# A routed two-layer network with adapters: the up product 512 columns wide in one bank, with the order of the prologue and of the end changed

### Which function is being tuned?

```python
# x (4, 256, 256); itok picks one of 8 adapters of rank 16 for each batch
h = einsum('btd,od->bto', x, W) + scaling * (x @ A_b.T) @ B_b.T
logits = h @ gate_w.T + gate_b            # 1024 tokens, 8 experts
top_vals, top_idx = top_k(logits, 2); routing = softmax(top_vals)
for e in range(8):
    u = h @ w1[e].T + b1[e]               # 512 columns
    glu, lin = u[:, 0::2], u[:, 1::2]
    y = glu * sigmoid(1.702 * glu) * (lin + 1.0)
    ye = y @ w2[e].T + b2[e]
    out += ye * (sum of routing where top_idx == e)[:, None]
return x + out
```

### What was edited?

- The up product writes 512 columns of one bank in 6 matmuls; before, it wrote 256 columns into each of two banks in 12. One semaphore (`s_up`) replaces two, so `gelu(i)` waits for the whole product.
- The weights of batches 0 and 1 are made first, and token blocks 0 to 3 are projected at once, with the logits as 8 further columns (264 wide). Then follow the logits of blocks 4 to 7, the other four weights, the projection of block 4, the ranks and the rest. Stores of `h` are issued earlier, and ACT's splits are spread between copies and stores.
- The loads of the weights of experts 5, 6 and 7, and of x, are queued only when all of `h` is stored.
- `up(i)` waits for the `w_lo` of its tile's own expert (a register, from `low_wait`), and no longer for expert i's.
- TensorE is given 9 products of 512 columns (two bf16 tiles of ones) at the start, behind the last copy of `h`, and behind the stores of `h`. Before, it had 32 products of 128 columns at the start alone.
- Of the eight additions of low pairs, DVE makes three before the last tile's `gate`, and five behind the loop.

```diff
-WARM = 32
+WARM = 9
@@ buffers
+        w_eff = sb("w_eff", [P, BATCH * KH, H + E])
+        gate_eff = w_eff[:].rearrange("p (b k) c -> p k b c", k=KH)[:, :, :, H:H + E]
-        ps_up = [up_banks[i][:, :, 0:I] for i in range(2)]
+        ps_up = [up_banks[i][:, 0].rearrange("p (v c) -> p v c", v=2) for i in range(2)]
@@ sync
-            for e in range(4, E):
+            load_weights(4)
+            sp.wait_ge(s_hstored, 16 * BATCH)
+            for e in range(5, E):
                 load_weights(e)
@@ scalar
-            copy_w(0)
-            copy_w(1)
-            split_high(2)
-            for n in range(2, BATCH * KH):
-                copy_w(n)
-            for j in range(JT):
-                ... (copy_h, a store after every second, four splits)
+            def copy_and_store_h(b):
+                for j in range(b * JB, (b + 1) * JB):
+                    copy_h(j)
+                    if j < (b + 1) * JB - 1:
+                        split_high(1)
+                act.wait_ge(s_hcopied, j + 1)
+                act.dma_start(by_token(h_rows[b * SEQ:(b + 1) * SEQ]), ...).then_inc(s_hstored, 16)
+                if b < BATCH - 1:
+                    split_high(1)
+            for n in range(4):
+                copy_w(n)
+            copy_and_store_h(0)
+            copy_and_store_h(1)
+            for n in range(4, BATCH * KH):
+                copy_w(n)
+                if n % 2:
                     split_high(1)
+            copy_and_store_h(2)
+            copy_and_store_h(3)
...
-                act.wait_ge(s_upglu, i + 1)
+                act.wait_ge(s_up, i + 1)
@@ vector
+            dve.tensor_scalar(low_wait[:], expert_of[:], PIECES, PIECES, ALU.mult, ALU.add).then_inc(s_lowwait, 1)
...
                 if s == TILES - 1:
-                    for j in range(JT):
-                        ...
-                        add_pairs(0, j, s_lowsum)
+                    add_low(range(3))
                 if live(s):
                     gate(s)
...
+            add_low(range(3, JT))
             for j in range(JT):
@@ tensor
-            effective_w(0)
-            effective_w(1)
+            for n in range(4):
+                effective_w(n)
             pe.wait_ge(s_geff, 2)
-            for j in range(JT):
+            for j in range(GROUP):
+                project(j, H + E)
+            for j in range(GROUP, JT - 1):
                 logits_of(j)
...
-            for n in range(2, BATCH * KH):
+            for n in range(4, BATCH * KH):
                 effective_w(n)
+            project(GROUP, H)
             ranks()
...
+            pe.wait_ge(s_hcopied, JT)
+            warm(WARM)
+            pe.wait_ge(s_hstored, 16 * BATCH)
+            warm(WARM)
...
             def up(i):
-                if i < E:
-                    pe.wait_ge(s_wlo, PIECES * (i + 1))
+                if i <= E:
+                    pe.wait_ge(s_wlo, low_waits[i] if i < E else PIECES * E)
                 pe.wait_ge(s_seed, i + 1)
                 pe.wait_ge(s_hTlo, i + 1)
-                for v, done in ((0, s_upglu), (1, s_uplin)):
-                    three_pass(ps_up[i % 2][:, v], hT_hi[:, i % 2], hT_lo[:, i % 2], e_of[i] * WC + v * I, 2 * I,
-                               False).then_inc(done, 1)
+                three_pass(up_banks[i % 2][:, 0], hT_hi[:, i % 2], hT_lo[:, i % 2], e_of[i] * WC, 2 * I,
+                           False).then_inc(s_up, 1)
```

More of the change, by code:

```diff
@@ L111, in build @@
         gate_scaled = sb("gate_scaled", [P, BATCH, E])
-        gate_eff = sb("gate_eff", [P, KH, BATCH, E])
         b_scaled = sb("b_scaled", [P, BATCH, H])
-        w_eff = sb("w_eff", [P, BATCH * KH, H])
+        w_eff = sb("w_eff", [P, BATCH * KH, H + E])
+        logit_raw = sb("logit_raw", [P, JT // 2, E])
         logits = sb("logits", [P, JT, E])
@@ L145, in build @@
         expert_of = sb("expert_of", [1, TILES], I32)
+        low_wait = sb("low_wait", [1, TILES], I32)
         ring_i = sb("ring_i", [1, 2 * SCATTERS], I32)
@@ L158, in build @@
         yT_lo = sb("yT_lo", [P, 2, I], F32R)
-        glu, y = w_eff[:, 0:2], w_eff[:, 2:4]
+        glu, y = w_eff[:, 0:2, 0:I], w_eff[:, 2:4, 0:I]
+        gate_eff = w_eff[:].rearrange("p (b k) c -> p k b c", k=KH)[:, :, :, H:H + E]
         xT_sb = big[:, 0:JT * H].rearrange("p (b k s) -> p b k s", b=BATCH, k=KH)
@@ L179, in build @@
         GROUP = JT // 2
-        ps_logit = [bank[3 + g][:, 0:GROUP * E].rearrange("p (j e) -> p j e", e=E) for g in range(2)]
-        ps_w = [bank[n][:, 0:H] for n in (5, 6, 7, 0, 5, 6, 7, 0)]
-        ps_h = [bank[(1, 2, 0)[j % 3]][:, 0:H] for j in range(JT)]
+        ps_logit = bank[4][:, 0:GROUP * E].rearrange("p (j e) -> p j e", e=E)
+        ps_w = [bank[n][:, 0:H] for n in (5, 6, 7, 3, 5, 6, 7, 3)]
+        ps_h = [bank[(1, 2, 0)[j % 3]][:, 0:H + E] for j in range(JT)]
         ps_rank = bank[3][:, 0:JT * E]
@@ L185, in build @@
         ps_idx = bank[0][:, 0:TILES]
-        ps_warm = bank[1][:, 0:P]
+        ps_warm = bank[1][:]
         ps_pT = bank[0][0:BR, :]
@@ L202, in build @@
             sem("b_gate_done"), sem("gate_scaled_made"), sem("gate_eff_done"), sem("gate_eff_made"))
-        s_logit = sem("logits_done")
+        s_logit, s_lograw = sem("logits_done"), sem("logits_copied")
         s_bscaled, s_weffdone, s_weff = sem("b_scaled_made"), sem("w_eff_done"), sem("w_eff_copied")
@@ L212, in build @@
         s_rowidx, s_pairidx = sem("row_idx_made"), sem("pair_idx_made")
-        s_expert, s_ring = sem("expert_of_made"), sem("ring_wait_made")
+        s_lowwait, s_expert, s_ring = sem("low_wait_made"), sem("expert_of_made"), sem("ring_wait_made")
         s_whi, s_whi_pool = sem("w_hi_made"), sem("w_hi_made_pool")
@@ L218, in build @@
         s_hT, s_hThi, s_hTlo = sem("hT_done"), sem("hT_hi_made"), sem("hT_lo_made")
-        s_upglu, s_uplin, s_glu, s_y = sem("up_glu_done"), sem("up_lin_done"), sem("glu_made"), sem("y_made")
+        s_up, s_glu, s_y = sem("up_done"), sem("glu_made"), sem("y_made")
         s_yT, s_yThi, s_yTlo = sem("yT_done"), sem("yT_hi_made"), sem("yT_lo_made")
@@ L385, in copy_w @@
                 act.wait_ge(s_weffdone, n + 1)
-                act.copy(w_eff[:, n], ps_w[n]).then_inc(s_weff, 1)
+                act.copy(w_eff[:, n, 0:H], ps_w[n]).then_inc(s_weff, 1)
             def copy_h(j):
                 act.wait_ge(s_hdone, j + 1)
-                act.copy(h_sb[:, j], ps_h[j]).then_inc(s_hcopied, 1)
+                if j < GROUP:
+                    act.copy(logit_raw[:, j], ps_h[j][:, H:H + E]).then_inc(s_lograw, 1)
+                act.copy(h_sb[:, j], ps_h[j][:, 0:H]).then_inc(s_hcopied, 1)
             act.wait_ge(s_gdone, 2)
-            act.copy(gate_eff[:, 1].rearrange("p b e -> p (b e)"), ps_gate[1]).then_inc(s_geff, 1)
+            act.copy(gate_eff[:, 1], ps_gate[1].rearrange("p (b e) -> p b e", e=E)).then_inc(s_geff, 1)
             act.wait_ge(s_b2, 16)
             act.copy(b2_parts[:], b2_sb[:]).then_inc(s_b2parts, 1)
-            copy_w(0)
-            copy_w(1)
-            split_high(2)
-            for n in range(2, BATCH * KH):
-                copy_w(n)
-            for j in range(JT):
[L402 to L408, removed]
+            def copy_and_store_h(b):
[4 more added lines that the diff above has]
+                act.wait_ge(s_hcopied, j + 1)
+                act.dma_start(by_token(h_rows[b * SEQ:(b + 1) * SEQ]),
+                              h_sb[:, b * JB:(b + 1) * JB].unsqueeze(1)).then_inc(s_hstored, 16)
+                if b < BATCH - 1:
+                    split_high(1)
+            for n in range(4):
+                copy_w(n)
+            copy_and_store_h(0)
[3 more added lines that the diff above has]
+                if n % 2:
                     split_high(1)
+            copy_and_store_h(2)
+            copy_and_store_h(3)
             act.wait_ge(s_gap, 2)
@@ L426, in hT_high @@
                 if i >= 2:
-                    act.wait_ge(s_uplin, i - 1)
+                    act.wait_ge(s_up, i - 1)
                 act.copy(hT_hi[:, i % 2], ps_hT).then_inc(s_hThi, 1)
             def gelu(i):
-                act.wait_ge(s_upglu, i + 1)
+                act.wait_ge(s_up, i + 1)
                 if i >= 2:
@@ L507, in _ @@
             dve.wait_ge(s_gdone, 1)
-            dve.tensor_copy(gate_eff[:, 0].rearrange("p b e -> p (b e)"), ps_gate[0]).then_inc(s_geff, 1)
+            dve.tensor_copy(gate_eff[:, 0], ps_gate[0].rearrange("p (b e) -> p b e", e=E)).then_inc(s_geff, 1)
             dve.wait_ge(s_b2parts, 1)
@@ L518, in choose @@
                 js, ns = slice(g * GROUP, (g + 1) * GROUP), slice(g * GROUP * TOPK, (g + 1) * GROUP * TOPK)
-                dve.wait_ge(s_logit, g + 1)
-                route(dve.tensor_tensor(logits[:, js], ps_logit[g],
+                if g == 0:
+                    dve.wait_ge(s_lograw, GROUP)
+                else:
+                    dve.wait_ge(s_logit, 1)
```

(64 more changed lines are left out.)

### Where does the old version spend its time?

One profiled execution on the slowest core, in us unless ns is written; L12 is line 12 of the kernel. 1 busy time (PEld: TensorE's weight loads), 2 busy tenths in 40 slices (PEclk: granted clock), 3 DMA queues, 4 the chain that ended last, 5 costly groups with the idle time before them and its releaser, 6 DMA issues.

```text
span 117.4 us, 2534 instructions
## 1 busy us (share of the span) xinstructions
PE 90.1 (77%) x702; PEld 84.7 (72%) x702; DVE 66.1 (56%) x206; ACT 64.0 (55%) x158; POOL 55.9 (48%) x74
## 2 busy tenths in 40 slices
PE   6999999980002798999979999999999999925000
PEld 6899878860000788899869999999999999924000
DVE  0355818929910259989875836636654445596500
ACT  4040644769950236678657876776777787611100
POOL 7600006000027889777777776777663333440400
PEclk9999589999555579999999999999999999998555
DMA  3899999999953313123332433233431215867820
GB/s 105 230 358 426 421 453 405 402 417 417 405 206 89 89 50 92 53 92 99 106 102 89 117 109 95 92 114 94 102 89 56 95 45 138 314 198 244 315 91 0
DMA packets 7340, 21.77 MB, mean 185 GB/s; under 512 B 1248, under 2 KB 1472, under 8 KB 7200
## 3 DMA queue, kind: packets, MB, share of 16 engines
q1 hardware_dynamic: 4240, 14.16, 32.0%
q0 software_dynamic: 2256, 6.16, 17.2%
q10 hardware_dynamic: 832, 1.29, 3.0%
HBM read 16.50 MB, written 5.11 MB: 184 GB/s over the span
## 4 chain that ended last, share of the span: by engine, by line
PE 68%; DMA 12%; DVE 7%; issue 3%; ACT 2%; POOL 1%; POOLq 0%; DVEq 0%
PE up_banks L766 26%; PE bank L766 14%; PE bank L669 8%; DMA h_rows<-big 7%; PE bank L759 5%; PE bank L785 4%; DMA pack_sb<-in_pack 3%; PE up_banks L703 3%; DVE base L627 3%; DVE w_lo L490 3%; DMA rows<-h_rows,row_idx 2%; PE up_banks L669 2%; PE up_banks L701 1%; PE bank L703 1%; POOL pair_rows L343 1%
## 5 line engine op out<-in xcount | busy, mean ns | idle before, releaser
L343 POOL DMA_INDIRECT pair_rows<-rows,pair_idx x23 | 23.9, 1040 | 20.2 <-ACT rows L444 15.6
L335 POOL DMA_INDIRECT rows<-h_rows,row_idx x23 | 22.7, 988 | 20.8 <-DMA h_rows<-big 14.4
L766 PE MATMUL up_banks<-w_hi,hT_hi 128*128 x92 | 28.4, 309 | 0.8 <-DVE w_lo L490 0.7
L766 PE MATMUL up_banks<-w_hi,hT_lo 128*128 x92 | 26.2, 285 | 0.0
L766 PE MATMUL up_banks<-w_lo,hT_hi 128*128 x92 | 26.2, 285 | 0.0
L759 PE MATMUL bank<-ident,rows 128*128 128x128 f32 x46 | 9.6, 292 | 12.5 <-DMA rows<-h_rows,row_idx 11.5
L766 PEld LDWEIGHTS up_banks<-w_hi,hT_hi 128*128 128x128 f32 x92 | 17.9, 194 | 1.4 <-issue 1.3
L766 PEld LDWEIGHTS up_banks<-w_lo,hT_hi 128*128 128x128 f32 x92 | 17.9, 195 | 0.0
L766 PEld LDWEIGHTS up_banks<-w_hi,hT_lo 128*128 128x128 f32 x92 | 17.9, 194 | 0.0
L624 DVE TENSOR_TENSOR yT_lo<-bank,yT_hi 128x256 fp32r<-128x256 f32 x23 | 9.6, 419 | 12.2 <-ACT yT_hi L440 12.1
L490 DVE TENSOR_TENSOR w_lo<-w_raw,w_hi 128x512 fp32r<-128x512 f32 x24 | 16.0, 718 | 0.0
(11 more groups left out here) (128 smaller groups left out, 157.9 us busy)
## 6 DMA issues: line engine op xcount, KB each, us to landing
w_raw<-in_w SPq DMA_DIRECT2D x8, 768.0 KB, 16.1
b_all<-in_b SPq DMA_DIRECT2D x1, 2048.0 KB, 17.4
big<-in_xT SPq DMA_DIRECT2D x4, 256.0 KB, 7.4
base<-in_x SPq DMA_DIRECT2D x1, 1024.0 KB, 27.1
h_rows<-big ACTq DMA_DIRECT2D x4, 256.0 KB, 7.4
big<-pair_rows SPq DMA_DIRECT2D x2, 512.0 KB, 4.5
big<-pair_rows SPq DMA_DIRECT2D x4, 256.0 KB, 3.7
out<-base SPq DMA_DIRECT2D x4, 256.0 KB, 2.1
```

The costliest lines, as they stand in the source:

```text
L335: pool.indirect_dma_start(rows[:, i], None, h_rows[:, :], bass.IndirectOffsetOnAxis(ap=row_idx[:, i:i + 1], axis=0)).then_inc(s_gather[i], 16)
L343: pool.indirect_dma_start(pairs[:, :], bass.IndirectOffsetOnAxis(ap=pair_idx[:, i:i + 1], axis=0), rows[:, i], None).then_inc(s_scatter[i ...
L766: last = pe.matmul(dst, lhsT[:, cut], which[:, bass.ds(weight + k * stride, I)], start=start and k == 0 and n == 0, stop=k == KH - 1 and n ...
```

### How fast was the old version?

| what | value |
|---|---|
| time, median of 3 runs | 119.58 us (119.14 to 125.25) |
| profiled execution: its own time / span of its trace | 119.18 us / 117.4 us |
| PE, PEld busy | 90.1 us (77%), 84.7 us (72%) |
| DVE, ACT, POOL busy | 66.1, 64.0, 55.9 us |
| share of the chain that ended last: PE / DMA / DVE | 68% / 12% / 7% |
| of it: PE L766 on the up banks / store of `h_rows` / DVE adds L627 / DVE `w_lo` L490 | 26% / 7% / 3% / 3% |
| ACT bias copy L421; ACT activation L434; DVE gate L617 | 589; 386; 422 ns each |
| DVE `w_lo` L490, ACT `w_hi` L381 | 718; 614 ns each |

### What was expected?

The prologue up to the first gather, the 23 tiles and the last tile with its additions set the end. 4.8 + 1.5 + 1.1 + 2.1 - 1.8 = 7.7 us off 119.58 gave 111.9 us, range 109.0 to 115.2.

### Did it help?

Change in run time: +4.1%.

| what | before | after |
|---|---|---|
| time, median | 121.39 us (119.14 to 125.25, 5 runs) | 124.38 us (123.70 to 125.68, 5 runs) |
| ratio after / before | | 1.041, 95% interval 1.030 to 1.052 |
| profiled execution: its own time / span | 119.18 / 117.4 us | 123.70 / 122.0 us |
| PE, PEld busy | 90.1, 84.7 us | 95.5, 74.0 us |
| PE starts the transposes of the first tile | 37.35 us | 39.25 us |

The kernel became 4% slower, where 111.9 us were forecast.

A forecast was written before the change was run, and what follows sets the result against it.

The forecast's parts named there:

- The prologue: Stretch up to the first gather: store of h lands before the pair list, list sets the gather near 28.8; 4.8 us won.
- Its first half: In the prologue: the last store of h shrinks from 7.63 to about 2.1 us and lands before the pair list.
- The warm products: Before the first tile: first up product goes from 2.57 us at half clock to 1.41; with its transposes, 1.5 us won.
- The tiles: The 23 tiles: activation behind the whole product takes 1.05 us against PE's 0.93 of other work; 0.08 us lost each, 1.8 in all.
- the wide product: In each tile's up product: perhaps 0.07 us of 1.41 saved in instruction overhead.
- The exact w_lo wait: Around tile 8: waiting for the tile's own expert removes a stall of about 1.1 us.
- The end: Last tile with its additions: five of eight additions leave the last gate's way, 5/8 of 3.29 us; 2.1 us won.
- The other side: About 118 us: ACT's wait for late load costs 5 us, tiles stall 0.15 us each; chance 0.05 within 2%, 0.01 slower.

### Why was the prediction wrong?

**The main cause.** The kernel became slower chiefly since the first gather came to stand behind DVE's splits and behind the held-back loads: it took 10.60 us instead of 2.79, a loss of 7.8 us where the faster store had won 5.9. On top came the activation's wait for the whole up product, 2.8 us; a register load in each early step, 2.6 us; and 0.9 us more in the early tiles through the late loads. These 14.1 us stand against 9.5 us won: 5.9 on the way to the gather, 1.2 in the early tiles, nearly all of it by the exact wait for `w_lo`, and 2.4 at the end. The span grew by the difference, 4.6 us.

- **The prologue, predicted 4.8 us won.** Its first half held: the store of h went from 7.63 to 4.04 us, not to the 2.1 supposed, the pair list was ready at 27.2 us and not at 28.8, and the first gather could start 5.9 us earlier (27.7 us against 33.6). The failed step is an unspoken one: that the gather behind it stays at its 2.79 us. It took 10.60. POOL's instruction alone took 5.06 us instead of 0.97, beside DVE's splits of weights from 27.2 to 32.7 us; before, the late store had kept the gather clear of those splits. The rest, 5.54 us instead of 1.82, passed behind 3.3 MB of loads released at that moment. Moving only DVE's splits behind the gather brought POOL's instruction to 0.97 us; moving the loads away too, in the kernel with the product in halves, brought the landing to 2.78 us. So 7.8 us were lost where 5.9 were won. Both parts stood in the profile before: DVE's splits are the next thing in its order behind the pair list, and the loads had to go somewhere.
- **The warm products, predicted 1.5 us won: nothing.** The first up product took 2.94 us, against 2.57. The clock row shows why: PE stood idle up to the gather's landing at 39.1 us, and the granted clock fell to about half for slices 13 to 15. The products ahead of this gap of 9.4 us didn't keep the clock up.
- **The tiles, predicted 1.8 us lost by the wait for y, 0.08 us a tile.** The mechanism was right, its size too small. A late tile went from 2.56 to 2.82 us, +0.26. The prediction credited the wide product with 0.07 us; where the stall is filled it takes 1.38 us against 1.41, so 0.03. With the product alone in halves again, the tiles took 2.8 us less and the time fell by about 3.2 us. The kernel before, with only its activation made to wait for both halves, took 125.05 us in its lowest run, 4.9% more than the lower runs of before, at 2.85 us a tile.
- **The exact w_lo wait, predicted 1.1 us won.** The stall at tile 8 went, but the register loads of that wait cost more: tiles 3 to 7 took about 3.04 us against 2.55. With loads and product as before, the changed kernel took 116.85 and 117.20 us in its lower runs; with the registers also loaded ahead of the tiles it took 114.30 in the median, 4.7% less than the kernel before, and its first tiles, up to the tenth transposes of y, took 2.6 us less (30.41 against 32.99). The kernel before took 31.63 us for the same tiles, 1.2 more; from the third transposes of y to the tenth, a stretch that holds its stall, it took 19.64 us against 18.53, so the exact wait won the 1.1 us predicted. No run has this wait alone.
- **The end, predicted 2.1 us won.** It held: the last tile's stretch shrank by 1.9 us, and the part behind it by 0.5.
- **The other side.** The prediction priced it at 118 us, with ACT waiting for expert 5's weights. ACT did wait 3.89 us for them, but was ready at 34.7 us, before the gather had landed: the same late loads did their harm through the gather.

The Trainium skill, in SBUF — State Buffer, "Who interferes with whom", has a VectorE instruction with two SBUF inputs contend with a GpSimd instruction that reads SBUF. The splits read two SBUF tensors and the gather reads its row numbers there; for the first gather the trace agrees, with 5.06 us against 0.97. The same section infers that such an instruction does not hold up the writing of descriptors. The later gathers agree with that, at 1.14 and 0.95 us beside nine splits; the first gather was held up in six traces, and there the measurement decides.

What is left open: why only the first gather waits for all of the splits, whether it is its reads or its writes that wait, and why a register load on PE's queue costs up to 0.4 us of a step in which PE has 2.5 us of products.

### What carries over to other kernels?

When a wait in front of a gather is shortened, look at what runs on the other engines at the new time: here the first POOL gather, put beside a row of two-input VectorE operations, waited for all of them (later gathers beside the same operations did not), and loads that were moved out of the store's way are then in the gather's. Before two halves are merged into one wide instruction, add up what the consumer of the first half did meanwhile: here PE had 0.93 us of other work for a chain that takes 1.04 us in the changed kernel, from PE's start on that work (95.71 us in a late tile) to the end of the gate (96.75), and the instructions of twice the width saved 0.03 us a tile. Registers that a loop waits on are best loaded before it, in one go, while the engine waits anyway.

### What did the runs show of the hardware?

- The instruction of the first gather on POOL took 0.97 or 0.98 us clear of DVE's float32 splits, and ended 0.85 to 0.87 us behind the last of the nine when it was issued beside them, wherever it began: 5.93, 5.48, 5.06, 2.25, 1.84 and 1.75 us long in six kernels. Later gathers did get in between: two issued beside nine splits took 1.14 and 0.95 us.
- Nine splits of DVE took 5.55 us beside POOL's gathers alone and 8.47 us beside gathers and casts: the two that met a row of POOL's 128x512 casts took 1.64 and 2.58 us, the other seven 0.68 to 0.74.
- Six matmuls of 512 columns took 1.38 us and twelve of 256 took 1.41 us, without a stall. After one, the two transposes showed 0.44 us on the chain instead of 0.22, and the product 1.45 us instead of 1.38: 0.29 us in all.
- A 128-row gather issued beside 3.3 MB of loads from another queue landed in 6.59 us instead of 2.78, at 35.25 us, while the last of the loads, x, was issued at 29.1 us and took 12.7: the gather was slowed by them, and not put behind them all.
- PE's first float32 products can take twice as long without a sign of it in the granted clock: with the loads at the start again, pairs of 256 columns took 0.85 us each until 13.5 us, where they took 0.43 in the changed kernel, the granted clock full in both profiles. The last store of h was issued 2.9 us later.
